# Order of loads in the queue of an expert layer, and expert numbers loaded in fours

### What is the reference?

```python
xt = x.reshape(T, D)                                    # D = 128, F = 256, E = 8
probs = softmax(xt @ Wg)
topv, topi = top_k(probs, 2)
cw = zeros((T, E)).at[arange(T)[:, None], topi].set(topv / topv.sum(-1))
h = gelu(einsum('td,edf->tef', xt, Wu))
y = einsum('tef,efd->ted', h, Wd)
moe = einsum('td,te->td', y, cw)                        # sum over the experts
out = moe + gelu(xt @ W1) @ W2
```

### Which lines change?

SyncE reads the numbers of a batch's four experts at a time. After the weights of batch 0 it waits for the scatter and loads the tokens of batches 0 and 1, and only then issues the weights of batch 1; then it reads the numbers of batches 2 and 3, and goes on as before. The other engines' programs are the same.

```diff
@@ -378,6 +378,11 @@
                     sp.dma_start(dst[half * SLOTS // 2:(half + 1) * SLOTS // 2, :].rearrange("(u p) d -> p u d", p=P),
                                  xg[:, :, :, :].rearrange("p s u d -> p (s u) d")).then_inc(zeroed, 16)
 
+            def find_experts(q, m):
+
+                return [sp.value_load(expert[0:1, q % 2, s:s + 1], min_val=0, max_val=E - 1)
+                        for s in range(m * PER, (m + 1) * PER)]
+
             def load_weights(m, q, experts):
 
                 if m < 2 and q >= 1:
@@ -415,13 +420,16 @@
                 if ffn:
                     q = c - 2
                     sp.wait_ge(expert_done, q + 1)
-                    experts = [sp.value_load(expert[0:1, q % 2, s:s + 1], min_val=0, max_val=E - 1)
-                               for s in range(BATCHES * PER)]
+                    experts = find_experts(q, 0)
                     load_weights(0, q, experts)
+                    experts += find_experts(q, 1)
+                    sp.wait_ge(scattered, GATHERS * (q + 1))
+                    load_slots(0, q)
+                    load_slots(1, q)
                     load_weights(1, q, experts)
-                    sp.wait_ge(scattered, GATHERS * (q + 1))
-                    for m in range(BATCHES):
-                        load_slots(m, q)
+                    experts += find_experts(q, 2) + find_experts(q, 3)
+                    load_slots(2, q)
+                    load_slots(3, q)
                     load_weights(2, q, experts)
                     load_weights(3, q, experts)
                 if scan:
```

### What does the profiler show before the change?

The page is one execution under the profiler, slowest core; times in us unless marked ns, Lnnn a source line. Parts: engine busy times, 40 slices in busy tenths (PEclk is TensorE's granted clock), DMA queues, the critical chain, the costliest instruction groups (busy, mean ns, idle before and its releaser), DMA issues.

```text
span 1463.9 us, 36709 instructions
## 1 busy us (share of the span) xinstructions
PE 1169.7 (80%) x13860; PEld 943.1 (64%) x13860; DVE 982.8 (67%) x2503; ACT 831.7 (57%) x1661; POOL 818.8 (56%) x749
## 2 busy tenths in 40 slices
PE   2499897979797979989797979799897979793542
PEld 0267666767585858677685858586776768582442
DVE  3287886858686877868586868778695857672210
ACT  1674574746575666757465756667574757341321
POOL 2543554565757574756656575747666563426332
PEclk7599998989898999989898989999898989896866
DMA  4000004233333333242333333332414233333343
GB/s 108 15 4 7 17 19 138 61 105 110 116 103 116 102 116 103 66 132 62 106 109 116 103 116 102 114 106 64 146 52 125 82 114 98 116 107 115 104 136 84
DMA packets 148128, 136.08 MB, mean 93 GB/s; under 512 B 15088, under 2 KB 110832, under 8 KB 147952
## 3 DMA queue, kind: packets, MB, share of 16 engines
q1 hardware_dynamic: 138464, 116.27, 26.7%
q0 software_dynamic: 8192, 16.79, 3.8%
q10 hardware_dynamic: 1296, 0.68, 0.2%
HBM read 102.23 MB, written 31.46 MB: 91 GB/s over the span
## 4 chain that ended last, share of the span: by engine, by line
PE 55%; SPq 12%; DVE 11%; DMA 9%; issue 8%; ACT 4%; POOL 1%; DVEq 0%; POOLq 0%; ACTq 0%
PE scan_ps L1175 12%; PE work L1282 11%; PE scan_ps L1195 9%; PE up_ps L1325 8%; SPq L418 8%; DMA xg<-slots_in 7%; PE y_ps L1214 5%; PE work L1221 5%; SPq L388 4%; DVE scan_ps L887 3%; DVE state L896 2%; ACT decay L659 2%; PE work L1243 1%; PE work L1272 1%; DMA w_batch<-in_w_ffn 1%
## 5 line engine op out<-in xcount | busy, mean ns | idle before, releaser
L887 DVE TENSOR_TENSOR scan_ps<-scan_ps,state 128x512 f32<-128x512 f32 x512 | 333.6, 693 | 208.2 <-PE scan_ps L1175 205.8
L659 ACT ACTIVATE decay<-dt,neg_a 128x256 f32<-128x256 f32 x1024 | 425.6, 499 | 1.1 <-DVE dt L926 0.5
L896 DVE TENSOR_SCALAR state<-scan_ps 128x512 f32<-128x512 f32 x512 | 329.2, 684 | 81.8 <-PE scan_ps L1195 80.2
L1175 PE MATMUL scan_ps<-ident,decay 128*128 128x128 f32 x2048 | 309.8, 291 | 19.8 <-DVE state L896 14.6
L1175 PEld LDWEIGHTS scan_ps<-ident,decay 128*128 128x128 f32 x2048 | 239.4, 148 | 71.8 <-DVE state L896 56.1
L678 ACT ACTIVATE xg_t<-work 128x512 f32<-128x512 f32 x64 | 38.4, 599 | 333.9 <-PE work L1221 215.0
L1195 PE MATMUL scan_ps<-dtx_tok,b_rows 32*128 32x128 f32 x4096 | 220.3, 297 | 7.8 <-DVE scan_ps L887 7.7
L1195 PEld LDWEIGHTS scan_ps<-dtx_tok,b_rows 32*128 32x128 f32 x4096 | 168.6, 186 | 81.4 <-DVE scan_ps L887 59.0
L1221 PE MATMUL work<-ident,xg 128*128 128x128 f32 x256 | 49.3, 324 | 176.6 <-DMA xg<-slots_in 172.0
L533 POOL DMA_INDIRECT slots_in<-h,place x128 | 127.0, 992 | 100.5 <-DVE place L1115 51.9
L1214 PE MATMUL y_ps<-state,c_diag 128*32 128x128 f32 x4096 | 165.8, 280 | 0.0
(11 more groups left out here) (147 smaller groups left out, 1472.9 us busy)
## 6 DMA issues: line engine op xcount, KB each, us to landing
w_batch<-in_w_ffn SPq DMA_DIRECT2D x256, 256.0 KB, 3.8
xg<-slots_in SPq DMA_DIRECT2D x64, 256.0 KB, 4.4
slots_out<-yo SPq DMA_DIRECT2D x64, 256.0 KB, 3.1
x_in<-in_x SPq DMA_DIRECT2D x64, 64.0 KB, 2.3
x_res<-in_x SPq DMA_DIRECT2D x64, 64.0 KB, 3.5
out_y<-base SPq DMA_DIRECT2D x64, 64.0 KB, 1.8
slots_in<-xg SPq DMA_DIRECT2D x4, 512.0 KB, 5.6
slots_in<-h,place POOLq DMA_INDIRECT x128, 2.2
```

The source lines that it names most:

```text
L659: nc.scalar.activation(decay[:, groups, n, :], dt[:, q % 2, tokens].rearrange("p (g b) -> p g b", b=BQ), ACT.Exp, scale=neg_a[:, n:n + 1]) ...
L887: nc.vector.tensor_tensor(half_of(i), half_of(i), rows_of_state(k + 1, i), ALU.mult).then_inc(decayed, 1)
L896: nc.vector.tensor_scalar(rows_of_state(k, i), half_of(i), -CLIP, CLIP, ALU.max, ALU.min).then_inc(state_done, 1)
L1175: last = nc.tensor.matmul(scan_ps[:, g // 2, g % 2 * D:(g % 2 + 1) * D], decay[:, at // BQ, :, :].rearrange("p n b -> p (n b)"), ident[:, ...
```

### How long did it take before?

| what | value |
|---|---|
| median of 3 runs | 1462.16 us |
| the profiled execution: its own time, its span | 1466.17 us, 1463.9 us |
| busy: TensorE, VectorE, ScalarE, GpSimd | 80%, 67%, 57%, 56% |
| the chain that ended last: PE, SPq, DVE, DMA | 55%, 12%, 11%, 9% |
| of it L418 (expert numbers), xg loads, L388 (weight issues) | 8%, 7%, 4% |
| L1282, `down` products | 130.7 us busy, 1024 matmuls |
| granted clock of TensorE, 704 to 711 us and 711 to 720 us | 0.50, 0.69 of full |
| the same, 690 to 698 us | 1.00 |
| issue to landing, median: token scatter, xg load, weights | 2.2, 5.5, 3.8 us |
| shortest issue to landing of an xg load | 2.5 us |

### What was predicted before the run?

TensorE was taken to bound the kernel except for its k = 7 token wait. Saving 128 us of wait and 28 us of clock, together 156 us, less 4 us for GpSimd, gave 1310 us, range 1285 to 1350.

### Faster or slower?

Faster: a run takes 8.7% less time than it did.

| | before | after |
|---|---|---|
| median | 1462.43 us (4 runs) | 1333.17 us (4 runs, 1332.78 to 1337.48) |
| ratio, 95% interval | | 0.9128, 0.9103 to 0.9153 |
| profiled span | 1463.9 us | 1335.2 us |
| TensorE's wait for tokens at k = 7 | 172.0 us | 53.4 us |
| TensorE busy | 1169.7 us | 1147.8 us |

Three lines of the page of the changed kernel: the span, the busy times, and the granted clock in 40 slices (tenths of full speed).

What follows compares the result with a forecast made beforehand.

Steps and rivals of the forecast that it cites:

- eight reads of expert numbers and four issues of weights: On SyncE's path to TensorE's k = 7 wait: the change takes off eight reads (4.6 us) and four issues (2.3 us).
- GpSimd's scatter of the tokens: Before the k = 7 token load: last scatter starts at 695.53, now sets the time; load goes out near 698.7.
- the landing of the load: Token load of batch 0 at k = 7: 3.5 to 4 us instead of 7.35, with only 1 MB of weights ahead.
- The wait's term: TensorE's token wait at k = 7: goes on near 702.5 instead of 710.5, 8 us a round, 128 us in sixteen.
- The clock's term: `down` product behind the k = 7 wait: shorter wait keeps the clock up, 2 us in each of 14 rounds, 28 us.
- GpSimd's: GpSimd's gathers and row products, busy to 711.7, past TensorE's wait; VectorE wants the next result 2 us later: costs 4 us.
- The rival: Batch 1 weights after 20 us, `up` at k = 9 waiting 10 us a round: near 1468 us; slower overall given 0.02.

### Why was the prediction right, and where its sizes were off?

The forecast was 1310 us with a range of 1285 to 1350, and the kernel went from 1462.4 to 1333.2 us. The main cause was forecast rightly: TensorE gets the tokens of batch 0 earlier at the scan step k = 7 of each of 16 rounds. In the 14 rounds with scan steps SyncE issues their load 4.1 us earlier on average and the load lands in 3.2 us instead of 6.6, so TensorE's wait for it fell from 172.0 to 53.4 us in all. These 118.6 us are most of the 128.7 us by which the profiled span fell.

- The forecast put eight reads of expert numbers and four issues of weights on the path to the wait: right. With the reads of the last eight expert numbers put off and the order of the loads left alone, the kernel took 1395.3 us and the wait was 105.9 us. With the order of the loads changed and all sixteen reads first, it took 1407.0 us with a wait of 119.7 us; this change takes four issues off the path and also 1 MB of weights out of the load's way, and no run parts the two. The two reductions of the wait, 66.1 and 52.3 us, sum to 118.4 us, where the whole change gave 118.6 us. That they add up so closely is in part luck, since the first of them was itself cut short by waiting for the scatter.
- It said that GpSimd's scatter of the tokens would then set the time: right. SyncE now waits for it in each round, 41.9 us in all. The load goes out 3.35 us after the start of the last scatter's instruction on average, and the estimate was 3.2 us.
- It took 3.5 to 4 us for the landing of the load instead of 7.35: right in kind, and a little too long. Over the 14 rounds the load of batch 0 takes 3.2 us (2.7 to 4.0) instead of 6.6 us. The median of all loads of tokens went from 4.4 to 3.2 us; the 5.5 us in the table of the profile before counts every DMA that names their buffer.
- The wait's term, 8 us a round and 128 us in all, was 118.6 us. The round that was read had a wait of 10.05 us, the longest of the 14, and those averaged 9.3 us (172.0 less 42.2 us in the last two). After the change they average 1.7 us, and the last two still wait about 15 us each, since TensorE has no scan steps there to fill the time. One round was taken for all sixteen.
- The clock's term, 2 us in each of 14 rounds or 28 us, came from the slow `down` product behind the long wait. TensorE's busy time fell by 21.9 us, and the mean granted clock of the profiled executions rose from 0.892 to 0.964. The reading that the long wait costs clock fits: in the 15 us behind it the grant was 0.82 before (711 to 726 us) and 1.00 after (649 to 664 us). But here too the round that was read was one of the worst. That product, which is the shared expert's, took 3.6 us there from its first matmul to its last, and 2.9 us on average over the 14 rounds; after the change it takes 2.2 us, and still 3.5 us in one round with a wait of 1.95 us. It gave 10.1 us in all, and the rest came from the scan's products and the turning of the tokens. No run changes the clock alone.
- The term that was furthest off for its size was GpSimd's: busy to 711.7 us, it was to cost "4 us in all", because its next result was wanted 2 us later. TensorE's other idle time grew by 11.8 us, 10.4 us of it the wait for the state that VectorE writes. GpSimd's order starts with the scatter, which did not move. With TensorE 8 us earlier, GpSimd comes out of its row products (3.8 us a round) when the inverse roots behind them, which VectorE needs for its normalising, are nearly due. VectorE seldom waits for these (3.8 us in all), but its normalising now runs while GpSimd's next products run, and that was missed: the 80 instructions on `x_in` went from a mean of 349 ns to 587, those beside a GpSimd product to 1.09 us.
- Two more runs show this. With GpSimd's row products moved from k = 7 to k = 13, and three small VectorE instructions moved out of their way, the kernel took 1327.3 us, beside 1337.0 us with only the small ones moved. TensorE's wait for the state was 13.9 us beside 22.8 us, and had been 14.6 us before the change. So the late GpSimd work costs some 10 us more than the row products cost in their new place, where they stretch one other VectorE instruction a round from 685 to 2003 ns.
- The terms off by 9.4 us (wait), 6.1 us (clock) and 7.8 us (other idle time) make up the 23 us by which the time lies above 1310. All three erred to the same side. What a kernel would take in which no VectorE instruction stretches beside a GpSimd product, or with a shorter scatter, was not tried.
- The rival was that the weights of batch 1 would come too late because they now stand behind the scatter, which would keep the time near 1468 us (its own terms give 1466 to 1470). It did not happen: all waits of TensorE for weights are 3.3 us in total.

Of VectorE's stretched instructions this is what the runs show. An instruction of scalar arithmetic from SBUF to SBUF on 128 x 4 numbers took 160 ns on average where it met almost no GpSimd product, and 1158 ns with the row products moved beside it. The Trainium skill, "SBUF — State Buffer", section "Who interferes with whom", says that a VectorE instruction in a two-port mode and a GpSimd instruction shut each other out, the later one waiting for the whole of the earlier one; that a VectorE instruction with two SBUF inputs contends with a GpSimd instruction that reads SBUF; and that one with at most one SBUF input, outside those modes, does not contend. The trace agrees in its durations, though it does not name the mode of an instruction: the scalar form (160 to 1158 ns) and the product of two SBUF tensors (263 to 1442 ns, 685 to 2003 ns) stretched, and the scan's instructions with an input in PSUM kept their means of 693 to 694 and 684 ns. The reciprocal between the two small instructions kept 178 ns as well.

### What carries over to other kernels?

When the longest wait of the bounding engine ends on a queue, list what the issuing engine does between the event and the issue, reads into registers too: here putting off eight reads of 0.57 us took 66 us off the wait, more than the 52 us that four issues and 1 MB of transfers taken out of the way gave together. Before the gain is booked, take the programs of the other engines that do not move with the wait, shift the bounding engine's times by the gain, and look for results that are then wanted before they are there, and for VectorE and GpSimd instructions that then run side by side. Take the sum over all rounds from the list of waits, and do not multiply the round that was read: it was the longest of fourteen here, and its slow product was among the slowest.

### What did the runs show of the hardware?

- SyncE took 0.57 us for each read of an expert number from SBUF into a register (16 in 9.2 us), more than for the issue of a 256 KB load (0.53 us). The Trainium skill, "DMA: Bandwidth & Descriptors", section "Latency and other measured facts", gives about 600 ns as the floor of a `tensor_load`. The whole step of 0.57 us lies near that, but the record of the load instruction alone is below it: 267 ns at the median of 256, and 260 ns at the least.
- VectorE instructions on 16 bytes a partition can take nearly as long as a GpSimd product beside them. One moved block of GpSimd's (two products of 1.9 us a round) made two of them take 1158 and 1442 ns instead of 160 and 263, and the kernel before the change 23 us slower, with no instruction added.
- A load of 256 KB landed 6.6 us after its issue on average (5.6 to 7.35) with 2 MB of weights issued right ahead of it, 4.4 us (3.8 to 5.0) where 1.3 to 3.1 us lay between, 5.4 us (4.3 to 6.35) behind 1 MB right ahead, and 3.2 us (2.7 to 4.0) behind 1 MB whose last issue was 3.4 to 5.9 us before.
